# First layer of the routed experts in columns, its weights copied to a fixed ring of two

## The chip, the cores and the metric

One core of one Trainium2 chip. The metric is the device time in microseconds (us) of one execution of the whole kernel. The kernel before took 805.94 us, the median of three runs (803.69 to 806.85).

## The reference, cut to what matters

The kernel computes a gated cross-attention block and then a mixture of experts. The change lies in the mixture. With `xf` the 2048 normalised tokens of 256 numbers, all in fp32:

```
gates = sigmoid(xf @ Wg);  vals, idx = top_k(gates, 2);  vals = vals / vals.sum()
shared = silu(xf @ Ws1) * (xf @ Ws3) @ Ws2
h      = silu(einsum('td,edf->tef', xf, We1)) * einsum('td,edf->tef', xf, We3)
routed = einsum('tef,efd,te->td', h, We2, w)          # 8 experts, f = 512, d = 256
out    = x + tanh(g_ffn) * (shared + routed) / 3
```

Only the two chosen experts of a token count, so the kernel computes `routed` on rows sorted by expert.

## The kernel before, in words

**Stages.** Projections and attention over four batches come first (to about 490 us of the span), then the shared expert over all tokens (`shared_up`, `shared_down`), then the routed part. While the shared expert runs, GpSimd scatters every token row twice to a DRAM table `routed_rows`, sorted by expert, and SyncE loads the weights of all eight experts into SBUF (`w13` holds We1 and We3, `w2` holds We2). The order on every engine is written out by hand, with semaphores.

**The routed part** runs over 39 tiles (`RTILES`) of 128 rows. Each tile belongs to one expert, whose number `emap[t]` is computed on the chip; an engine that needs it loads it into a register (`value_load`) and addresses the weights by it. On TensorE (PE), a tile is this, in this order, pipelined over neighbours (`rt` is the loop's tile):

1. `up(rt+1)`: the first layer. xT, the tile's rows turned to columns (128x128, two pieces k), is the stationary operand; the expert's weights stream, 512 columns at a time: four fp32 matmuls, two for We1 (m=0) and two for We3 (m=1), L1411. The product has rows of tokens: 128 tokens x 512.
2. Between its two halves, `hidden_to_columns(rt)`: four 128x128 transposes turn the hidden rows of the tile before, L1418.
3. `rows_to_columns(rt+2)`: two transposes turn the input rows of the tile after, L1400.
4. `down(rt)`: the second layer, four matmuls of 256 columns, L1425, into PSUM bank 6.

ScalarE (ACT) has, per tile, `tanh` (L672), `copy_hidden` (L677, transposed hidden to SBUF), `copy_rows` (L667, turned rows to SBUF) and `routed_out` (L683, the scaled result). VectorE (DVE) has the two operations of `hidden` (L927, L931). GpSimd (POOL) adds the 128 result rows into the output by an indirect DMA (L1142) and waits for it to land before the next one (`add_rows`); its semaphore `add_turn` lets SyncE load the rows of the tile four further on (L502). 36 of the 39 tiles run in a hardware loop of nine iterations of four tiles (`Fori`, L1487); tiles 36 to 38 follow it unrolled.

An fp32 matmul of the program appears in the trace as two passes, each with a weight load of its own: four matmuls of L1411 are eight weight loads (PEld) and eight matmuls (PE). A transpose is one pass.

`V` is an SBUF buffer; after the attention its first part holds `xr`, the rows that are scattered, and its last part the routing tables, `emap` among them.

Of the kernel before, what the change touches and what calls it, by code (L numbers as in the profile page):

```python
# [26 lines left out]
ALU = mybir.AluOpType  # L27
ACT = mybir.ActivationFunctionType
AX = mybir.AxisListType.X

P = 128
BATCH, SEQ, DM, DC = 4, 512, 256, 128
HEADS, HD = 16, 16
EXPERTS, FF, TOPK = 8, 512, 2
KT = DM // P
QT = SEQ // P
TOK = BATCH * SEQ
NTILE = TOK // P
# [8 lines left out]
XW = DM + 2  # L47
FT = FF // P
# [3 lines left out]
A_BANK = 0  # L52
B_BANK = 4
O_BANK, MISC_BANK = 6, 7
DOWN_BANK = 6

# [9 lines left out]
def build(nc, x, ctx_in, w_proj, w_cross, w_out, part_bias, row_params, Wg, Ws1, Ws3, Ws2, We1, We3, We2, out):  # L68
    with ExitStack() as ctx:
# [3 lines left out]
        def sem(name):  # L73
            return ctx.enter_context(nc.semaphore(name))
# [7 lines left out]
        ps = ctx.enter_context(nc.psum_tensor("ps", [P, 8, 512], F32))  # L82


        ident = sb("ident", [P, P])
# [23 lines left out]
        V = sb("V", [P, BATCH, 2, QT, DM])  # L109
# [26 lines left out]
        w13 = w_e[:, :, 0:2 * KT * FF].rearrange("p e (m k f) -> p e m k f", m=2, k=KT)  # L136
        w2 = w_e[:, :, 2 * KT * FF:].rearrange("p e (f n) -> p e f n", f=FT)
# [6 lines left out]
        def cut2(words):  # L144
            at2[0] += words
            assert at2[0] <= s2_words, at2[0]
            return arena2[:, at2[0] - words:at2[0]]
# [27 lines left out]
        gated = vaug_words[:, 2 * FF:4 * FF].rearrange("p (r f) -> p r f", r=2)  # L175
# [7 lines left out]

        xrow = cut2(4 * XW).rearrange("p (r c) -> p r c", r=4)
        xT = cut2(2 * KT * P).rearrange("p (r k t) -> p r k t", r=2, k=KT)
        hid = cut2(2 * FF).rearrange("p (r f) -> p r f", r=2)
        hT = cut2(2 * FF).rearrange("p (r f t) -> p r f t", r=2, f=FT)
        yout = cut2(2 * DM).rearrange("p (r c) -> p r c", r=2)
        wg_sb = sb("wg_sb", [P, KT, EXPERTS])

        xr = V[:, :, :, :, :].rearrange("p b y q c -> p (b y q c)")[:, 0:NTILE * XW].rearrange(
            "p (n c) -> p n c", n=NTILE)
        rt = V[:, :, :, :, :].rearrange("p b y q c -> p (b y q c)")[:, NTILE * XW:]
        rat = [0]

        def rcut(words):
# [34 lines left out]
        emap = rcut(RTILES).bitcast(I32)  # L231
# [16 lines left out]
        def ahead(name, n):  # L248
            return sem(name), n
# [7 lines left out]
        shared_w_in, expert_w_in = sem("shared_w_in"), sem("expert_w_in")  # L257
# [22 lines left out]
        exp_done, EXP0 = ahead("exp_done", 2)  # L280
        masked = sem("masked")
        av_done, AV0 = ahead("av_done", 16)
        o_copied, OC0 = ahead("o_copied", 1)
# [11 lines left out]
        emap_ready, slots_ready, row_tail = sem("emap_ready"), sem("slots_ready"), sem("row_tail")  # L295
        HALVES = 2
        scattered = [sem(f"scattered{h}") for h in range(HALVES)]
        row_in = [sem(f"row_in{r}") for r in range(4)]
        xt_done = sem("xt_done")
        xT_ready, XT0 = ahead("xT_ready", 1)  # L300
        up_done, UP0 = ahead("up_done", 4)
        tanh_done = sem("tanh_done")
        gated_ready = sem("gated_ready")
        hid_ready, HID0 = ahead("hid_ready", 2)
        ht_done = sem("ht_done")
        hT_ready, HT0 = ahead("hT_ready", 1)
        down_done, DOWN0 = ahead("down_done", 2)
        yout_ready, YO0 = ahead("yout_ready", 2)
        row_out = [sem(f"row_out{r}") for r in range(2)]
# [203 lines left out]
        def _(act):  # L513
# [2 lines left out]
            act.wait_ge(rstd_const, 1)  # L516
            act.copy(warm[:], eps_c[:]).then_inc(table_warm, 1)
            act.dma_start(wproj[:, 1], w_proj[:, 1]).then_inc(proj_in[1], 16)
            for s, n in ((exp_done, EXP0), (o_copied, OC0), (xT_ready, XT0), (hT_ready, HT0)):
                act.sem_inc(s, n)  # L520
            act.wait_ge(bias_in, 16)

# [138 lines left out]
                    router_exp(BATCH)  # L661


            def copy_rows(t, r):
                act.wait_ge(xt_done, t + 1)
                act.wait_ge(up_done, UP0 + 2 * t - 2)
                act.copy(xT[:, r % 2].rearrange("p k t -> p (k t)"), ps[:, 0, 0:DM]).then_inc(xT_ready, 1)  # L667
# [3 lines left out]
                act.wait_ge(hid_ready, HID0 + t - 1)  # L671
                act.activation(th[:, r % 2], ps[:, 1 + r % 2], ACT.Tanh, scale=0.5).then_inc(tanh_done, 1)  # L672

            def copy_hidden(t, r):
                act.wait_ge(ht_done, t + 1)
                act.wait_ge(down_done, DOWN0 + t - 1)
                act.copy(hT[:, r % 2].rearrange("p f t -> p (f t)"), ps[:, 5]).then_inc(hT_ready, 1)  # L677

            def routed_out(rt, r):

                act.wait_ge(down_done, DOWN0 + rt + 1)
                act.wait_ge(add_turn, ADD0 + rt - 1)
                act.activation(yout[:, r % 2], ps[:, DOWN_BANK, 0:DM], ACT.Copy,  # L683
                               scale=xrow[:, r, DM + 1:DM + 2]).then_inc(yout_ready, 1)

            def step(t, r, todo):
                if todo >= 2:
                    tanh(t + 1, r + 1)
                copy_hidden(t, r)
                if todo >= 3:  # L690
                    copy_rows(t + 2, r + 2)

            copy_rows(0, 0)
            copy_rows(1, 1)
            tanh(0, 0)
            for r in range(2):
# [11 lines left out]
        def _(dve):  # L708
# [215 lines left out]
            def hidden(t, r):  # L924
                a, b_ = ps[:, 1 + r % 2], ps[:, 3 + r % 2]
                dve.wait_ge(tanh_done, t + 1)
                dve.scalar_tensor_tensor(out=gated[:, r % 2], in0=th[:, r % 2], scalar=1.0, in1=a, op0=ALU.add,  # L927
                                         op1=ALU.mult).then_inc(gated_ready, 1)
                dve.wait_ge(gated_ready, t + 1)
                dve.wait_ge(up_done, UP0 + 2 * t + 2)  # L930
                dve.tensor_tensor(hid[:, r % 2], gated[:, r % 2], b_, ALU.mult).then_inc(hid_ready, 1)  # L931

            def shared_hidden(c, f):
                i = FT * c + f
# [10 lines left out]
            def shared_out(t):  # L945
                dve.wait_ge(sh_down, t + 1)
                if t >= 2:
                    dve.wait_ge(row_out[t % 2], 16 * (t // 2))
                dve.scalar_tensor_tensor(out=yout[:, t % 2], in0=ps[:, 5 + t % 2, 0:DM], scalar=ffn_c[:, 0:1],
                                         in1=xall[:, t], op0=ALU.mult, op1=ALU.add).then_inc(yout_ready, 1)  # L950
# [16 lines left out]
                        shared_out(QT * (c - 1) + f)  # L967
            for f in range(FT):
                shared_out(QT * (BATCH - 1) + f)
            hidden(0, 0)  # L970
            with dve.Fori(0, (RTILES - 2) // 4) as i:
                for r in range(4):
                    hidden(4 * i + r + 1, r + 1)
            for rt in range((RTILES - 2) // 4 * 4 + 1, RTILES):
                hidden(rt, rt % 4)

# [180 lines left out]
        def _(pe):  # L1157
# [242 lines left out]
                    mm = pe.transpose(ps[:, 0, P * k:P * k + P], xrow[:, r, P * k:P * k + P], ident[:])  # L1400
                mm.then_inc(xt_done, 1)

            def up(t, r, e, turn_hidden=None):

                pe.wait_ge(xT_ready, XT0 + t + 1)
                pe.wait_ge(hid_ready, HID0 + t - 1)
                for m in range(2):
                    if m and turn_hidden:
                        turn_hidden()
                    for k in range(KT):  # L1410
                        mm = pe.matmul(ps[:, 1 + 2 * m + r % 2], xT[:, r % 2, k], w13[:, e, m, k], start=k == 0, stop=k == KT - 1)  # L1411
                    mm.then_inc(up_done, 1)

            def hidden_to_columns(t, r):
                pe.wait_ge(hid_ready, HID0 + t + 1)
                pe.wait_ge(hT_ready, HT0 + t)
                for f in range(FT):
                    mm = pe.transpose(ps[:, 5, P * f:P * f + P], hid[:, r % 2, P * f:P * f + P], ident[:])  # L1418
                mm.then_inc(ht_done, 1)

            def down(t, r, e):
                pe.wait_ge(hT_ready, HT0 + t + 1)
                pe.wait_ge(yout_ready, YO0 + NTILE + t)
                for f in range(FT):
                    mm = pe.matmul(ps[:, DOWN_BANK, 0:DM], hT[:, r % 2, f], w2[:, e, f], start=f == 0, stop=f == FT - 1)  # L1425
                mm.then_inc(down_done, 1)

            def shared_up(c, f):
# [49 lines left out]
            pe.wait_ge(emap_ready, 1)  # L1478
            pe.wait_ge(expert_w_in, 16 * 3 * EXPERTS)
            pe.wait_ge(sh_hid, BATCH * FT)  # L1480
            up(0, 0, pe.value_load(emap[0:1, 0:1], min_val=0, max_val=EXPERTS - 1))
            pe.wait_ge(yout_ready, YO0 + NTILE)

            def expert(rt):
                return pe.value_load(emap[0:1, bass.ds(rt, 1)], min_val=0, max_val=EXPERTS - 1)

            with pe.Fori(0, (RTILES - 2) // 4) as i:  # L1487
                this = expert(4 * i)
                for r in range(4):
                    rt = 4 * i + r  # L1490
                    after = expert(rt + 1)
                    up(rt + 1, r + 1, after, lambda: hidden_to_columns(rt, r))
                    rows_to_columns(rt + 2, (r + 2) % 4, i + 1 + (r + 2) // 4)
                    down(rt, r, this)
                    this = after
            for rt in range((RTILES - 2) // 4 * 4, RTILES):
                if rt + 1 < RTILES:
                    up(rt + 1, rt + 1, expert(rt + 1), lambda: hidden_to_columns(rt, rt))
                else:
                    hidden_to_columns(rt, rt)  # L1500
                if rt + 2 < RTILES:
                    rows_to_columns(rt + 2, (rt + 2) % 4, (rt + 2) // 4 + 1)
                down(rt, rt, expert(rt))
# [50 lines left out]
```

## Time and profile before

| | us |
|---|---|
| median of three runs | 805.94 |
| the profiled execution, its own time | 803.69 |
| its span, first to last instruction | 802.0 |
| PE busy | 769.9 (96%) |
| DVE busy | 425.1 (53%) |
| ACT busy | 393.4 (49%) |
| POOL busy | 236.8 (30%) |
| granted TensorE clock, mean | 0.995 |

Busy time of PE counts from the start of the first of overlapping matmuls to the modelled end of the last, so 96% means that its queue was hardly ever empty, not that it computed at its peak. The span starts with the first instruction; 1.7 us of the execution's time lie around it.

### The profile page before, as it was taken

What the parts mean: (1) busy time and instruction counts of PE and PEld (TensorE: products, weight loads), DVE (VectorE), ACT (ScalarE), POOL (GpSimd) and SP (SyncE); (2) the same over time, 40 slices, a digit from 0 to 9 for tenths busy, and PEclk for the clock granted to TensorE, in tenths of its full rate; (3) what the DMA queues carried; (4) which work ended last, traced back from release to release, by engine and by line L of the source; (5) the groups of instructions that cost most, each with busy time, mean ns of one, the idle gap of its engine ahead of it and who ended that gap; (6) DMA issues with size and microseconds to landing.
All of it is one profiled execution on the core that took longest, in us unless ns stands there. A gap on an engine that the chain in (4) does not pass through costs nothing.

```text
span 802.0 us, 12357 instructions
## 1 busy us (share of the span) xinstructions
PE 769.9 (96%) x4039; PEld 395.7 (49%) x4040; DVE 425.1 (53%) x638; ACT 393.4 (49%) x831; POOL 236.8 (30%) x277
## 2 busy tenths in 40 slices
PE   8999989999999999999999999999999999999993
PEld 4555433433533435343443345557556666666662
DVE  3568887777688776878767026633222222222220
ACT  2553377777577676667767841110233333333331
POOL 3874442211121211312103220572122232322222
PEclk9999999999999999999999999999999999999997
DMA  5895672233434222344300053694123222232321
GB/s 165 268 259 167 187 215 76 76 86 91 107 101 100 63 80 68 102 101 101 82 28 2 9 188 127 193 323 136 26 47 46 46 42 45 45 46 46 46 39 20
DMA packets 60191, 80.06 MB, mean 100 GB/s; under 512 B 8816, under 2 KB 47472, under 8 KB 60144
## 3 DMA queue, kind: packets, MB, share of 16 engines
q1 hardware_dynamic: 52560, 69.58, 31.4%
q0 software_dynamic: 7152, 9.34, 7.2%
q10 hardware_dynamic: 432, 0.53, 0.2%
q8 instruction: 27, 0.44, 0.2%
q14 instruction: 20, 0.16, 0.1%
HBM read 49.86 MB, written 29.56 MB: 99 GB/s over the span
## 4 chain that ended last, share of the span: by engine, by line
PE 81%; DVE 12%; issue 3%; ACT 2%; POOL 1%; DMA 0%; DVEq 0%; POOLq 0%; ACTq 0%
PE ps L1411 17%; PE ps L1273 11%; PE ps L1257 10%; DVE maxes L764 9%; PE ps L1425 8%; PE ps L1238 7%; PE ps L1436 7%; PE ps L1212 4%; PE ps L1445 3%; PE ps L1418 2%; PE ps L1311 2%; PE ps L1287 2%; PE ps L1241 1%; PE ps L1400 1%; ACT arena L587 1%
## 5 line engine op out<-in xcount | busy, mean ns | idle before, releaser
L764 DVE TENSOR_REDUCE maxes<-ps 128x2 f32<-128x1024 f32 (+3 forms) x256 | 252.6, 1021 | 76.6 <-PE ps L1241 40.5
L587 ACT ACTIVATE arena<-ps 128x512 f32<-128x512 f32 (+3 forms) x512 | 239.7, 519 | 94.2 <-PE ps L1257 90.8
L1257 PE MATMUL ps<-arena 98*128 98x512 bf16 (+3 forms) x512 | 168.7, 343 | 4.2 <-ACT arena L587 3.4
L1238 PE MATMUL ps<-arena 96*128 96x512 bf16 (+3 forms) x512 | 156.2, 340 | 6.8 <-DVE maxes L764 6.6
L1411 PE MATMUL ps<-arena 128*128 x312 | 147.2, 595 | 0.1
L1273 PE MATMUL ps<-arena 128*32 128x512 f32 (+3 forms) x1024 | 115.9, 524 | 2.6 <-issue 1.2
L1257 PEld LDWEIGHTS ps<-arena 98*128 98x128 bf16 x512 | 48.5, 97 | 139.7 <-ACT arena L587 122.2
L1142 POOL DMA_INDIRECT out<-arena x39 | 60.6, 1553 | 184.0 <-ACT arena L683 180.9
L927 DVE SCALAR_TENSOR_TENSOR arena<-arena,ps 128x512 f32<-128x512 f32 x39 | 26.8, 687 | 139.0 <-ACT arena L672 139.0
L1088 POOL TENSOR_SCALAR_AFFINE_SELECT arena<-arena 128x512 f32<-128x512 f32 x64 | 40.7, 637 | 134.8 <-ACT arena L587 134.4
L1411 PEld LDWEIGHTS ps<-arena 128*128 128x128 f32 x312 | 55.6, 190 | 42.0 <-issue 40.5
L1425 PE MATMUL ps<-arena 128*128 x312 | 73.9, 380 | 0.8 <-ACT arena L677 0.8
L1238 PEld LDWEIGHTS ps<-arena 96*128 96x128 bf16 x512 | 49.4, 98 | 39.8 <-DVE maxes L764 22.9
L1425 PEld LDWEIGHTS ps<-arena 128*128 128x128 f32 x312 | 56.3, 190 | 7.5 <-issue 1.5
L1436 PE MATMUL ps<-arena 128*128 128x512 f32 x128 | 57.7, 593 | 0.0
L1047 POOL TENSOR_TENSOR arena<-arena 128x256 f32<-128x256 f32 x16 | 11.6, 727 | 151.4 <-DVE arena L783 151.4
L1241 PE MATMUL ps<-causal_b,ident_b 128*128 128x128 bf16 x256 | 52.7, 219 | 0.0
L672 ACT ACTIVATE arena<-ps 128x512 f32<-128x512 f32 x39 | 23.3, 597 | 52.1 <-PE ps L1411 52.1
L1029 POOL TENSOR_TENSOR arena<-arena 128x512 bf16<-128x512 f32 x32 | 36.9, 1157 | 27.7 <-ACT arena L535 26.3
L1212 PE MATMUL ps<-arena 128*128 128x512 f32 x96 | 44.1, 597 | 0.9 <-ACT arena L530 0.8
L683 ACT ACTIVATE arena<-ps,arena 128x256 f32<-128x256 f32 x39 | 18.5, 475 | 52.5 <-PE ps L1425 52.5
L667 ACT COPY arena<-ps 128x256 f32<-128x256 f32 x39 | 14.5, 373 | 60.0 <-PE ps L1400 60.0
(146 smaller groups left out, 746.1 us busy)
## 6 DMA issues: line engine op xcount, KB each, us to landing
stacks<-arena SPq DMA_DIRECT2D x32, 384.0 KB, 3.0
arena<-stacks SPq DMA_DIRECT2D x64, 192.0 KB, 3.5
arena<-in_We SPq DMA_DIRECT2D x24, 512.0 KB, 8.4
arena<-stacks SPq DMA_DIRECT2D x64, 128.0 KB, 3.5
arena<-routed_rows SPq DMA_DIRECT2D x39, 129.0 KB, 2.1
arena<-stacks SPq DMA_DIRECT2D x64, 64.0 KB, 3.6
routed_rows<-pad SPq DMA_DIRECT2D x9, 387.0 KB, 4.4
out<-arena SPq DMA_DIRECT2D x16, 128.0 KB, 2.6
```

The source lines that it names most:

```text
L587: act.activation(prob[:, v % 4, h, q0:SEQ], ps[:, b_bank(b, g, h)[0], q0:SEQ], ACT.Exp, scale=SCALE).then_inc(exp_done, 1)
L764: dve.tensor_reduce(maxes[:, r, y, 2 * pair:2 * pair + 2, qt], ps[:, slot:slot + 2, 0:keys], AX, ALU.max).then_inc(a_maxed, 1)
L1088: pool.affine_select(out=diag, in_=diag, compare_op=ALU.is_ge, fill=0.0, base=0, pattern=[[0, G], [1, P]], channel_multiplier=-1).then_inc ...
L1142: pool.indirect_dma_start(out=out[:, :], out_offset=bass.IndirectOffsetOnAxis(ap=xrow[:, r, DM:DM + 1].bitcast(mybir.dt.uint32), axis=0), ...
L1212: mm = pe.matmul(bank, wproj[:, t, k, P * half:P * half + P], xnT[:, k], start=k == 0, stop=k == KT - 1)
L1238: mm = pe.matmul(ps[:, slot + s, 0:keys], stk[0:ROWS, g, 2 * y, h, P * qt:P * qt + P], stk[0:ROWS, g, 2 * y + 1, h, 0:keys], start=True, s ...
L1241: mm = pe.matmul(ps[:, slot + s, keys - P:keys], ident_b[:], causal_b[:], start=False, stop=True)
L1257: pe.matmul(ps[:, bank, q0:SEQ], stk[0:STACKED, g, 2 * y + 1, h, P * j:P * j + P], stk[0:STACKED, g, 2 * y, h, q0:SEQ], start=True, stop=T ...
L1273: mm = pe.matmul(ps[32 * h:32 * h + 32, O_BANK, q0:SEQ], vaug[:, g % 2, v, h], prob[:, v % 4, h, q0:SEQ], start=j == 0, stop=j == QT - 1)
L1411: mm = pe.matmul(ps[:, 1 + 2 * m + r % 2], xT[:, r % 2, k], w13[:, e, m, k], start=k == 0, stop=k == KT - 1)
L1425: mm = pe.matmul(ps[:, DOWN_BANK, 0:DM], hT[:, r % 2, f], w2[:, e, f], start=f == 0, stop=f == FT - 1)
L1436: mm = pe.matmul(ps[:, 1 + 2 * m + i % 2], w13[:, EXPERTS, m, k, P * f:P * f + P], xTs[c][:, k], start=k == 0, stop=k == KT - 1)
```

## The change

The first layer of a routed tile is computed with the operands exchanged: the weights are stationary, in blocks of 128 columns, and xT streams with its 128 columns. The product then has the hidden units as rows and the tokens as columns, which is what the second layer needs, so `hidden_to_columns` and `copy_hidden` go and `hidden` writes hT itself. The weights that are loaded stand at a fixed place: VectorE copies the tile's We1, ScalarE its We3 (128x1024 fp32 each) from `w13` to `w13_now`, a ring of two that lies over `xr` in `V`. So VectorE and ScalarE load the expert's number, and wait, the first time, for the scatter of `xr` and for the expert weights. The second layer's bank becomes 5 and 6 in turn.

```diff
-DOWN_BANK = 6
+DOWN_BANK = 5
...
+        w13_now = V[:, :, :, :, :].rearrange("p b y q c -> p (b y q c)")[:, 0:2 * 2 * KT * FF].rearrange(
+            "p (r m k f) -> p r m k f", r=2, m=2, k=KT)
...
+            def choose_w3(t, r):
+                e = act.value_load(emap[0:1, bass.ds(t, 1)], min_val=0, max_val=EXPERTS - 1)
+                if not (isinstance(t, int) and t < 2):
+                    act.wait_ge(up_done, UP0 + 2 * t - 2)
+                act.copy(w13_now[:, r % 2, 1], w13[:, e, 1]).then_inc(w3_chosen, 1)
+
...
-            def copy_hidden(t, r):
-                act.wait_ge(ht_done, t + 1)
-                act.wait_ge(down_done, DOWN0 + t - 1)
-                act.copy(hT[:, r % 2].rearrange("p f t -> p (f t)"), ps[:, 5]).then_inc(hT_ready, 1)
-
...
             def step(t, r, todo):
+                if todo >= 3:
+                    choose_w3(t + 2, r)
                 if todo >= 2:
                     tanh(t + 1, r + 1)
-                copy_hidden(t, r)
                 if todo >= 3:
                     copy_rows(t + 2, r + 2)
 
+            act.wait_ge(emap_ready, 1)
+            act.wait_ge(expert_w_in, 16 * 3 * EXPERTS)
+            for h in range(HALVES):
+                act.wait_ge(scattered[h], 16 * 2 * NTILE // HALVES)
+            choose_w3(0, 0)
+            choose_w3(1, 1)
             copy_rows(0, 0)
...
-                dve.tensor_tensor(hid[:, r % 2], gated[:, r % 2], b_, ALU.mult).then_inc(hid_ready, 1)
+                dve.tensor_tensor(hT[:, r % 2], gated[:, r % 2], b_, ALU.mult).then_inc(hid_ready, 1)
+
+            def choose_w1(t, r):
+                e = dve.value_load(emap[0:1, bass.ds(t, 1)], min_val=0, max_val=EXPERTS - 1)
+                if not (isinstance(t, int) and t < 2):
+                    dve.wait_ge(up_done, UP0 + 2 * t - 3)
+                dve.tensor_copy(w13_now[:, r % 2, 0], w13[:, e, 0]).then_inc(w1_chosen, 1)
...
             for f in range(FT):
                 shared_out(QT * (BATCH - 1) + f)
+                if f == 1:
+                    dve.wait_ge(emap_ready, 1)
+                    dve.wait_ge(expert_w_in, 16 * 3 * EXPERTS)
+                    for h in range(HALVES):
+                        dve.wait_ge(scattered[h], 16 * 2 * NTILE // HALVES)
+                if f in (1, 2):
+                    choose_w1(f - 1, f - 1)
             hidden(0, 0)
+            choose_w1(2, 0)
             with dve.Fori(0, (RTILES - 2) // 4) as i:
                 for r in range(4):
                     hidden(4 * i + r + 1, r + 1)
+                    choose_w1(4 * i + r + 3, r + 3)
...
-            def up(t, r, e, turn_hidden=None):
+            def up(t, r):
 
                 pe.wait_ge(xT_ready, XT0 + t + 1)
                 pe.wait_ge(hid_ready, HID0 + t - 1)
                 for m in range(2):
-                    if m and turn_hidden:
-                        turn_hidden()
-                    for k in range(KT):
-                        mm = pe.matmul(ps[:, 1 + 2 * m + r % 2], xT[:, r % 2, k], w13[:, e, m, k], start=k == 0, stop=k == KT - 1)
+                    pe.wait_ge(w3_chosen if m else w1_chosen, t + 1)
+                    for f in range(FT):
+                        for k in range(KT):
+                            mm = pe.matmul(ps[:, 1 + 2 * m + r % 2, P * f:P * f + P], w13_now[:, r % 2, m, k, P * f:P * f + P],
+                                           xT[:, r % 2, k], start=k == 0, stop=k == KT - 1)
                     mm.then_inc(up_done, 1)
 
-            def hidden_to_columns(t, r):
+            def down(t, r, e):
                 pe.wait_ge(hid_ready, HID0 + t + 1)
-                pe.wait_ge(hT_ready, HT0 + t)
+                pe.wait_ge(yout_ready, YO0 + NTILE + t - 1)
                 for f in range(FT):
-                    mm = pe.transpose(ps[:, 5, P * f:P * f + P], hid[:, r % 2, P * f:P * f + P], ident[:])
-                mm.then_inc(ht_done, 1)
-
-            def down(t, r, e):
-                pe.wait_ge(hT_ready, HT0 + t + 1)
-                pe.wait_ge(yout_ready, YO0 + NTILE + t)
-                for f in range(FT):
-                    mm = pe.matmul(ps[:, DOWN_BANK, 0:DM], hT[:, r % 2, f], w2[:, e, f], start=f == 0, stop=f == FT - 1)
+                    mm = pe.matmul(ps[:, DOWN_BANK + r % 2, 0:DM], hT[:, r % 2, P * f:P * f + P], w2[:, e, f],
+                                   start=f == 0, stop=f == FT - 1)
                 mm.then_inc(down_done, 1)
```

How the change moves instructions, at two places. PE, one tile inside the hardware loop, before: the register operations (ISA, REGISTER_ALU) set the expert's address for L1411, and the transposes of L1418 stand between the halves.

```order
L1405 REGISTER_ALU
L1411 ISA
L1411 MATMUL ps<-arena 128x512
L1411 ISA
L1411 MATMUL ps<-arena 128x512
L1418 MATMUL ps<-ident,arena 128x128 x4
L1411 ISA
L1411 MATMUL ps<-arena 128x512
L1411 ISA
L1411 MATMUL ps<-arena 128x512
L1400 MATMUL ps<-ident,arena 128x128 x2
L1423 REGISTER_ALU
```

The same place of the changed kernel (its L1436 is the first layer, L1425 `rows_to_columns`, L1444 the second layer, L1505 the load of the expert's number, which here only the second layer uses):

```order
L1505 TENSOR_LOAD V
L1505 ISA x2
L1430 REGISTER_ALU
L1436 MATMUL ps<-arena,V 128x128 x16
L1425 MATMUL ps<-ident,arena 128x128 x2
L1442 REGISTER_ALU
L1444 ISA
L1444 MATMUL ps<-arena 128x256
```

Four matmuls of 512 columns and four transposes became sixteen matmuls of 128 columns without register operations; the load of the number now stands ahead of the first layer's wait for xT. In the trace's terms the loop body of four tiles went from 242 of PE's instructions to 381 (two loads and two matmuls for an fp32 matmul, one of each for a transpose).

ScalarE, one tile inside the loop, before:

```order
L670 REGISTER_ALU
L672 ACTIVATE arena<-ps 128x512
L677 COPY arena<-ps 128x512
L665 REGISTER_ALU
L666 ISA
L667 COPY arena<-ps 128x256
L683 ACTIVATE arena<-ps,arena 128x256
```

and in the changed kernel (L670 is the weight copy, L680 tanh, L675 `copy_rows`, L686 `routed_out`):

```order
L667 TENSOR_LOAD V
L667 ISA x2
L669 ISA
L670 ISA
L670 COPY V<-arena 128x1024
L678 REGISTER_ALU
L680 ACTIVATE arena<-ps 128x512
L673 REGISTER_ALU
L675 COPY arena<-ps 128x256
L686 ACTIVATE arena<-ps,arena 128x256
```

A copy of 512 elements behind tanh went, and a number's load and a copy of 1024 elements ahead of tanh came.

## Rows read from the trace of the kernel before

**Rows 1.** Page, busy time by engine; and the windows view of 36 routed tiles.

```profile
PE 769.9 (96%) x4039; PEld 395.7 (49%) x4040; DVE 425.1 (53%) x638; ACT 393.4 (49%) x831; POOL 236.8 (30%) x277
...
569.55:780.25 210.70, 210.61 (x794) 129.05 (x792) 49.49 (x72) 69.14 (x144) 55.93 (x36) 1.00 0.28 44
```

**Rows 2.** Groups of instructions, 569.55 to 780.25 us: busy us, mean ns | idle before.

```profile
L1411 PE MATMUL ps<-arena 128*128 x289 | 136.8, 595 | 0.1
L1425 PE MATMUL ps<-arena 128*128 x289 | 68.5, 379 | 0.0
L1142 POOL DMA_INDIRECT out<-arena x36 | 55.9, 1554 | 172.6 <-ACT arena L683 172.6
...
L927 DVE SCALAR_TENSOR_TENSOR arena<-arena,ps 128x512 f32<-128x512 f32 x36 | 24.7, 687 | 131.6 <-ACT arena L672 131.6
...
L1418 PE MATMUL ps<-ident,arena 128*128 128x128 f32 x144 | 21.6, 273 | 0.0
L672 ACT ACTIVATE arena<-ps 128x512 f32<-128x512 f32 x36 | 21.5, 597 | 46.5 <-PE ps L1411 46.5
...
L683 ACT ACTIVATE arena<-ps,arena 128x256 f32<-128x256 f32 x36 | 17.1, 475 | 46.1 <-PE ps L1425 46.1
```

**Rows 3.** Timeline of one routed tile: start us, length us, engine, line.

```profile
682.66 0.60 PE L1418 MATMUL ps<-ident,arena 128*128 128x128 f32 x4
...
682.99 0.30 PEld L1411 LDWEIGHTS ps<-arena 128*128 128x128 f32 x2
683.10 1.88 PE L1411 MATMUL ps<-arena 128*128 x4
683.43 0.58 ACT L677 COPY arena<-ps 128x512 f32<-128x512 f32 x1
...
684.82 0.38 PE L1400 MATMUL ps<-ident,arena 128*128 128x128 f32 x2
...
684.93 1.60 PEld L1425 LDWEIGHTS ps<-arena 128*128 128x128 f32 x8
685.03 1.89 PE L1425 MATMUL ps<-arena 128*128 x8
...
685.31 0.37 ACT L667 COPY arena<-ps 128x256 f32<-128x256 f32 x1 [1.30 <-PE ps L1400]
...
686.76 1.88 PE L1411 MATMUL ps<-arena 128*128 x4
...
688.48 0.60 PE L1418 MATMUL ps<-ident,arena 128*128 128x128 f32 x4
```

**Rows 4.** Timeline of the router's matmuls: 8 columns each, full fp32 loads.

```profile
492.45 1.85 PE L1329 MATMUL ps<-wg_sb,arena 128*128 128x8 f32 x16
492.45 1.75 PEld L1329 LDWEIGHTS ps<-wg_sb,arena 128*128 128x128 f32 x15 [0.24 <-issue]
```

**Rows 5.** Timeline where the shared expert ends and the routed part begins.

```profile
556.55 0.48 DVE L949 SCALAR_TENSOR_TENSOR arena<-ps,ffn_c,xall 128x256 f32<-128x256 f32 x1 [1.24 <-PE ps L1445]
...
558.50 0.48 DVE L949 SCALAR_TENSOR_TENSOR arena<-ps,ffn_c,xall 128x256 f32<-128x256 f32 x1 [1.47 <-DMA out<-arena]
...
560.24 5.37 PE L1411 MATMUL ps<-arena 128*128 x12
```

**Rows 6.** Timeline of the end: tiles 37 and 38.

```profile
784.12 1.89 PE L1425 MATMUL ps<-arena 128*128 x8
...
787.32 1.55 POOL L1142 DMA_INDIRECT out<-arena  x1 [4.05 <-ACT arena L683]
...
791.97 1.55 POOL L1142 DMA_INDIRECT out<-arena  x1 [3.10 <-DMA out<-arena]
```

**Rows 7.** PE's loads of an expert's number, L1485: duration ns min/median/max.

```profile
L1485 PEldq FUSED_REGOPS  x86: 46/151/156, 561.3 to 785.5; - x86
L1485 PEldq TENSOR_LOAD <-V x50: 297/302/579, 561.0 to 785.1; - x50
```

**Rows 8.** DMA queues, 555 to 590 us: packets, MB, share; a queue that brings instructions.

```profile
q8 instruction: 2, 0.03, 0.3%
```

More of the change, by code:

```diff
@@ L185, in build @@
         xT = cut2(2 * KT * P).rearrange("p (r k t) -> p r k t", r=2, k=KT)
-        hid = cut2(2 * FF).rearrange("p (r f) -> p r f", r=2)
-        hT = cut2(2 * FF).rearrange("p (r f t) -> p r f t", r=2, f=FT)
+        hT = cut2(2 * FF).rearrange("p (r c) -> p r c", r=2)
+        cut2(2 * FF)
         yout = cut2(2 * DM).rearrange("p (r c) -> p r c", r=2)
@@ L193, in build @@
         rt = V[:, :, :, :, :].rearrange("p b y q c -> p (b y q c)")[:, NTILE * XW:]
+        w13_now = V[:, :, :, :, :].rearrange("p b y q c -> p (b y q c)")[:, 0:2 * 2 * KT * FF].rearrange(
+            "p (r m k f) -> p r m k f", r=2, m=2, k=KT)
+        assert 2 * 2 * KT * FF <= NTILE * XW
         rat = [0]
@@ L298, in build @@
         row_in = [sem(f"row_in{r}") for r in range(4)]
+        w1_chosen, w3_chosen = sem("w1_chosen"), sem("w3_chosen")
         xt_done = sem("xt_done")
@@ L304, in build @@
         hid_ready, HID0 = ahead("hid_ready", 2)
-        ht_done = sem("ht_done")
-        hT_ready, HT0 = ahead("hT_ready", 1)
         down_done, DOWN0 = ahead("down_done", 2)
@@ L518, in _ @@
             act.dma_start(wproj[:, 1], w_proj[:, 1]).then_inc(proj_in[1], 16)
-            for s, n in ((exp_done, EXP0), (o_copied, OC0), (xT_ready, XT0), (hT_ready, HT0)):
+            for s, n in ((exp_done, EXP0), (o_copied, OC0), (xT_ready, XT0)):
                 act.sem_inc(s, n)
@@ L682, in routed_out @@
                 act.wait_ge(add_turn, ADD0 + rt - 1)
-                act.activation(yout[:, r % 2], ps[:, DOWN_BANK, 0:DM], ACT.Copy,
+                act.activation(yout[:, r % 2], ps[:, DOWN_BANK + r % 2, 0:DM], ACT.Copy,
                                scale=xrow[:, r, DM + 1:DM + 2]).then_inc(yout_ready, 1)
             def step(t, r, todo):
+                if todo >= 3:
+                    choose_w3(t + 2, r)
                 if todo >= 2:
                     tanh(t + 1, r + 1)
-                copy_hidden(t, r)
                 if todo >= 3:
                     copy_rows(t + 2, r + 2)
+            act.wait_ge(emap_ready, 1)
[4 more added lines that the diff above has]
+            choose_w3(1, 1)
             copy_rows(0, 0)
@@ L1480, in _ @@
             pe.wait_ge(sh_hid, BATCH * FT)
-            up(0, 0, pe.value_load(emap[0:1, 0:1], min_val=0, max_val=EXPERTS - 1))
+            up(0, 0)
             pe.wait_ge(yout_ready, YO0 + NTILE)
@@ L1487, in _ @@
             with pe.Fori(0, (RTILES - 2) // 4) as i:
-                this = expert(4 * i)
                 for r in range(4):
                     rt = 4 * i + r
-                    after = expert(rt + 1)
-                    up(rt + 1, r + 1, after, lambda: hidden_to_columns(rt, r))
+                    this = expert(rt)
+                    up(rt + 1, r + 1)
                     rows_to_columns(rt + 2, (r + 2) % 4, i + 1 + (r + 2) // 4)
                     down(rt, r, this)
-                    this = after
             for rt in range((RTILES - 2) // 4 * 4, RTILES):
                 if rt + 1 < RTILES:
-                    up(rt + 1, rt + 1, expert(rt + 1), lambda: hidden_to_columns(rt, rt))
-                else:
-                    hidden_to_columns(rt, rt)
+                    up(rt + 1, rt + 1)
                 if rt + 2 < RTILES:
```

## The prediction

> **What bounds the kernel now.** The page comes first: PE is busy for 96% of the span and no other engine for more than 53%. Then the windows view of the routed part: over 36 tiles PE is busy for 210.61 of 210.70 us, at a granted clock of 1.00, which is the 2.4 GHz level, and no other engine for more than a third [rows 1]. So here a tile costs what PE's stream costs, 210.70 / 36 = 5.85 us. The groups of instructions give the members: L1411 has 8 passes a tile (289 in 36 tiles), L1425 8, L1418 4 [rows 2]. Their durations (595, 379, 273 ns) overlap and are no price. The price is the distance from start to start, which the timeline gives [rows 3]: (1.88 - 0.595) / 3 = 0.429 us for a pass of 512 columns, (1.89 - 0.379) / 7 = 0.216 for 256, (0.60 - 0.273) / 3 = 0.109 for a transpose. Hence 8 x 0.429 + 6 x 0.109 + 8 x 0.216 = 5.81, and from 682.66 to 688.48 the timeline shows 5.82. Over 36 tiles that is 209.5 of the 210.7 us. The other 1.2 us are lost where the loop turns round: PE's sequencer waits there for `copy_hidden` (ends at 684.01, while L1425 starts at 685.03), so it is only 1.0 us ahead, and the branch and two loads of an expert's number (0.30 us each, and register operations of some 0.15) use that up [rows 3, 7].
>
> **The change, part by part.**
>
> *First layer, the term that decides.* Each of 39 tiles had 8 passes of 512 columns, 3.43 us. It gets 16 matmuls, 32 passes of 128 columns, each with a full fp32 weight load. No row before shows such a chain; two neighbours bound it. A transpose streams 128 fp32 columns and stands at 0.109 us, so a pass is not cheaper. A full fp32 load is priced by the router, whose matmuls have 8 columns and hide nothing: fifteen loads in 1.75 us, each of about 0.19, stand (1.75 - 0.19) / 14 = 0.111 us apart [rows 4]. If load and stream overlap, a pass costs the longer, 0.111; if not, the sum, 0.220. Three rows say that they overlap. Eight loads of L1425 lie under passes of 256 columns that stand at 0.216, which is what the columns need by themselves: half of 0.429 is 0.215. And two places show the new case itself once each: a full load under a stream of 128 columns. The load for L1411 starts at 682.99 under the last transpose, and its matmul starts at 683.10; the load for L1425 starts at 684.93 under the second transpose of L1400, its matmul at 685.03 [rows 3]. So I take 0.111: 32 x 0.111 = 3.56, **0.13 more a tile, 5 us in 39 tiles**. The ends are 0.109 (2.3 us in all) and 0.220.
>
> Against that stands a rule of the Trainium skill ("TensorE: Matmul & The Clock Gate", Part 3, "The mechanism"): a weight load overlaps matmuls in flight only if it goes to another row group. By it every pass of the new chain would cost load plus stream. The rows of L1425, whose loads and streams use all 128 rows, do not agree with it; it is a rival below.
>
> *Transposes of the hidden rows.* 4 x 0.109 = 0.436 us a tile leave PE. Those of tile 38 do not count (see the end), so 38 x 0.436 = **16.6 us less**.
>
> *The loop's turn.* The wait on `copy_hidden` goes. `down` now waits for a hidden tile that is ready before PE starts the first layer ahead of it. The wait that is left is xT: `copy_rows` ends at 685.68, a good 1.0 us before L1411 starts at 686.76 [rows 3]. It is as close as the old one, but the load of the number now stands ahead of that wait, and behind it come 16 matmuls without register operations. So nothing need run dry: **1.2 us less**, at worst 0.
>
> *What ScalarE does instead.* Take the start of up(t+1) as 0 and a tile as 5.5 us. `routed_out` of the tile before ends at about 0.2 + 0.48 = 0.7. Loading the number costs about 0.5 [rows 7]; the copy of 1024 elements at most twice the 0.58 of the copy of 512 [rows 3], so it ends by 2.4. Behind it on this engine is tanh, due at 2.0 when the first half is done: now at 2.4 to 3.0, for which DVE waits. Then `copy_rows`, whose transposes are done only at about 4.1, as before. So the copy delays only tanh, by 0.4; the hidden tile is ready at about 4.6, and `down` wants it more than a tile later. The weights themselves are wanted two tiles after the place they overwrite came free. ScalarE is busy for about 0.48 + 1.16 + 0.60 + 0.37 + 0.5 = 3.1 of 5.5 us.
>
> *What VectorE does more.* Two operations of 0.687 and a copy of 1024, at most two of the 0.687 [rows 2], and a number: 3.2 of 5.5 us. The copy follows `hidden`, and the next tanh comes 3 us after that. Cost 0; the cover is PE's stream.
>
> *The start.* DVE does two copies between the last `shared_out`. After the one that ends at 557.03 the first copy ends by 558.9, so the next, at 558.50 before, comes 0.4 late and the last some 1.5 late [rows 5]. PE waits for the last only behind up(0), which runs from 560.24 to 563.8. ScalarE has nothing to do from 550 on and finishes its two copies before the first turned rows exist at 558.4. Cost 0, at worst 2.
>
> *POOL, SyncE and the end.* One add to the next takes 791.97 - 787.32 = 4.65 us, landing included [rows 6], so POOL's chain fits into 5.5 and SyncE's row loads, which follow it, keep their distance. After `down(37)` (starts at 784.12) the end hangs on the add of tile 37 and then 4.65 us on that of tile 38. So what tile 38 saves, its transposes and a wait, brings nothing.
>
> Sum: 5 - 16.6 - 1.2 = -12.8 us. Against the profiled execution, 803.69, that gives 791; that run was the fastest of the three, and from the median of 805.94 it gives **793**, my forecast. A measurement of this kernel can tell about 0.5% (4 us) from no change.
>
> **The rivals.**
>
> *Loads not hidden: slower.* If a pass of 128 columns does not cover its load, a pass costs 0.111 + 0.109 = 0.220, the first layer 7.0 us: 39 x 3.6 - 17.8 = +123 us, near 928. The point from which it decides is (3.43 + 0.44 + 0.03) / 32 = 0.122 us a pass; beyond it the change loses. For it speaks only that load and stream are equally long, with nothing to spare, in a chain of 32 where the rows show single ones. Against it speak the three places above. 5%. This is also what the rule of the Trainium skill quoted above would make of the time.
>
> *Another engine sets the pace: no gain, or slower.* Place: ScalarE between `routed_out` and `copy_rows`, or POOL's adds. ScalarE's row has 1.1 us to spare before `copy_rows` is due and PE 1.0 behind that; number and copy would have to cost over 2 us more than taken. POOL has 5.5 - 4.65 = 0.85 to spare; if VectorE's SBUF copies hold it up by 1.2 us an add, a tile is back at 5.85 and the time at about 805. Against it: POOL's add starts 1.3 us after `routed_out` does, some 1.5 into the tile, and the copy on VectorE comes later, at 4.5 or so. 6%, half of it within 0.5%, half slower.
>
> *Instructions late.* The loop's body grows from 242 to 381 instructions of PE. An instruction queue still brings two packets between 555 and 590 us, in the loop's first pass [rows 8], and in the rest of the loop the same view shows none. If the longer body had to be brought again at each of 8 turns, and each cost up to the 4.65 us of the one DMA round trip that the rows show, that would be +37 - 13, near 830; PE's queue would hide part. 2%. The Trainium skill ("Runtime: NRT & Kernel Launch", "Instruction fetch mechanics") says that a taken branch out of a window of two pages of 256 instructions forces a fetch; 381 instructions can stand in two such pages or in three.
>
> **How the numbers follow.** The forecast has 85%. No change has 5%: half of the second rival, and a pass at about 0.12. Slower has 10%: 5 for the loads, 2 for the instructions, 3 for another engine. The range: a pass at 0.109 and the fastest run give 803.69 - 15.6 = 788; a pass at 0.116, no gain at the loop's turn and the slowest run give 806.85 - 5.7 = 801. I take 787 to 800. The slower cases lie far off and are left out, as they hold no more than 2 in 10.
>
> **What would show it.** In the profile after: the first layer's passes 0.111 us apart (0.109 to 0.112) and its loads as well; a tile of 5.51 us, the same at the loop's turn; PE without idle time from 560 on; no wait of PE on the weight copies; add after add over 5.4 us apart with POOL still waiting for ScalarE. Passes beyond 0.122, or a PE that waits for ACT or DVE at the first layer, would make it wrong.

## The result and the profile after

The changed kernel takes 794.17 us (median of 4 runs, 791.86 to 796.52) against 806.25 us for the kernel before in the same session (803.69 to 806.85): ratio 0.9859, 95% interval 0.9831 to 0.9887. The span of the profiled execution went from 802.0 to 790.1 us.

The page's busy time by engine after the change, beside that of [rows 1]:

```profile
PE 756.9 (96%) x4819; PEld 462.7 (59%) x4820; DVE 452.4 (57%) x678; ACT 412.4 (52%) x832; POOL 236.4 (30%) x277
```

The windows view of 35 routed tiles after the change (us; busy time of PE, PEld, DVE, ACT, POOL; clock; DMA share; GB/s):

```profile
569.72:762.86 193.14, 193.14 (x1471) 185.92 (x1470) 72.43 (x105) 84.20 (x140) 54.35 (x35) 1.00 0.31 47
```

193.14 / 35 = 5.518 us a tile, with the turns of the loop in it, against 5.85 [rows 1]. PE has no idle time in it, and its weight loads (PEld) are now nearly as busy as its matmuls: 185.92 us of 193.14, where 129.05 of 210.70 were before.

The timeline of one tile after the change, from one second layer (L1444) to the next; L1436 is the first layer, L1425 `rows_to_columns`, L670 and L947 the two weight copies:

```profile
683.88 1.89 PE L1444 MATMUL ps<-arena 128*128 x8
...
684.80 0.70 DVE L947 COPY V<-arena 128x1024 f32 x1 [0.25 <-issue]
685.39 3.76 PEld L1436 LDWEIGHTS ps<-arena,V 128*128 128x128 f32 x32
685.60 3.73 PE L1436 MATMUL ps<-arena,V 128*128 128x128 f32 x32
...
686.61 1.05 ACT L670 COPY V<-arena 128x1024 f32 x1 [0.33 <-issue]
687.08 1.55 POOL L1167 DMA_INDIRECT out<-arena  x1 [3.96 <-ACT arena L686]
687.59 0.60 ACT L680 ACTIVATE arena<-ps 128x512 f32<-128x512 f32 x1
...
689.17 0.38 PE L1425 MATMUL ps<-ident,arena 128*128 128x128 f32 x2
...
689.39 1.89 PE L1444 MATMUL ps<-arena 128*128 x8
```

A matmul here has 0.275 us, so the 32 passes stand (3.73 - 0.275) / 31 = 0.1115 us apart, and so do the loads, (3.76 - 0.192) / 31 = 0.115 with the one that waits behind the tile before. The first layer takes 689.17 - 685.60 = 3.57 us (8 x 0.429 = 3.43 before), the second layer and the turned rows what they took before [rows 3]; the transposes of the hidden rows are gone. 3.57 + 0.22 + 1.73 = 5.52.

One thing is new, at the end. PE's timeline around the loop's exit:

```profile
761.13 1.89 PE L1444 MATMUL ps<-arena 128*128 x8
762.86 3.73 PE L1436 MATMUL ps<-arena,V 128*128 128x128 f32 x32
766.43 0.38 PE L1425 MATMUL ps<-ident,arena 128*128 128x128 f32 x2
767.10 1.99 PE L1444 MATMUL ps<-arena 128*128 x8 [0.29 <-issue]
```

The second layer of tile 36 starts 767.10 - 761.13 = 5.97 us after that of tile 35, 0.45 late. Behind the loop `expert(rt)` stands after the first layer, and the view of L1505's instructions between 755 and 772 us shows that the first of its loads was issued at 766.1, 1.0 us ahead of the matmuls that need it:

```profile
L1505 PEldq TENSOR_LOAD <-V x3: 299/302/303, 766.1 to 771.8; - x3
```

**Where the 11.9 us of the span come from.** The first layer starts at 560.62 instead of 560.24 (0.4 later); from there to the last add of POOL (L1142 at 791.97 [rows 6], L1167 at 780.17 after) it is 219.55 instead of 231.73 us, 12.2 less. These are 36 distances of second layers at 5.82 [rows 3] against 35 at 5.518 and one at 5.97 (10.4), eight turns of the loop (1.2) and the first and last tiles (0.6).

### The profile page after: what moved, and what is told of

Same layout as the page of the kernel before. It is cut to its first block, busy times and chain, and to the rows that moved or that the text cites. A ratio compares the mean times of both kernels' runs of the same rounds, so it can differ in the third digit from the quotient of the medians.

```text
span 790.1 us, 14121 instructions
## 1 busy us (share of the span) xinstructions
PE 756.9 (96%) x4819; PEld 462.7 (59%) x4820; DVE 452.4 (57%) x678; ACT 412.4 (52%) x832; POOL 236.4 (30%) x277
## 4 chain that ended last, share of the span: by engine, by line
PE 79%; DVE 12%; issue 3%; ACT 2%; POOL 1%; DMA 1%; DVEq 0%; POOLq 0%; ACTq 0%
PE ps L1436 18%; PE ps L1298 11%; PE ps L1282 10%; DVE maxes L774 9%; PE ps L1444 8%; PE ps L1263 7%; PE ps L1456 7%; PE ps L1237 4%; PE ps L1465 4%; PE ps L1336 2%; PE ps L1312 2%; PE ps L1266 1%; PE ps L1425 1%; ACT arena L589 1%; PE ps L1187 1%
## 5 line engine op out<-in xcount | busy, mean ns | idle before, releaser
L1436 PEld LDWEIGHTS ps<-arena,V 128*128 128x128 f32 x1248 | 145.2, 192 | 1.9
L1436 PE MATMUL ps<-arena,V 128*128 128x128 f32 x1248 | 145.5, 275 | 0.0
L1167 POOL DMA_INDIRECT out<-arena x39 | 60.6, 1553 | 171.9 <-ACT arena L686 169.0
L1444 PE MATMUL ps<-arena 128*128 x312 | 73.7, 380 | 0.3 <-issue 0.3
L1444 PEld LDWEIGHTS ps<-arena 128*128 128x128 f32 x312 | 56.3, 190 | 6.6 <-issue 0.5
L670 ACT COPY V<-arena 128x1024 f32 x39 | 40.7, 1045 | 18.3 <-issue 15.6
L686 ACT ACTIVATE arena<-ps,arena 128x256 f32<-128x256 f32 x39 | 18.5, 474 | 55.0 <-PE ps L1444 55.0
L675 ACT COPY arena<-ps 128x256 f32<-128x256 f32 x39 | 14.5, 372 | 55.4 <-PE ps L1425 55.4
```

The lines of the kernel that those rows point to most:

```text
L670: act.copy(w13_now[:, r % 2, 1], w13[:, e, 1]).then_inc(w3_chosen, 1)
L1167: pool.indirect_dma_start(out=out[:, :], out_offset=bass.IndirectOffsetOnAxis(ap=xrow[:, r, DM:DM + 1].bitcast(mybir.dt.uint32), axis=0), ...
L1436: mm = pe.matmul(ps[:, 1 + 2 * m + r % 2, P * f:P * f + P], w13_now[:, r % 2, m, k, P * f:P * f + P], xT[:, r % 2, k], start=k == 0, stop= ...
L1444: mm = pe.matmul(ps[:, DOWN_BANK + r % 2, 0:DM], hT[:, r % 2, P * f:P * f + P], w2[:, e, f], start=f == 0, stop=f == FT - 1)
```

## Experiments

Three theories stood against each other: the gain is PE time, passes of 0.111 us in and transposes out; the gain is the chain from transposes over a copy to the second layer that went; and the weight copies or POOL set a bound of their own. The distance of two second layers in the loop is the measure, since it repeats to 0.01 us in a profile, while the runs of one kernel spread over up to 6 us.

### The changed kernel again

No edit.

> The changed kernel once more, on the chip of the next three, as their base. Theory (PE's stream of passes sets the routed part, a pass of 128 columns costs the 0.111 us of its weight load): a tile of 5.52 us at every place of the loop, 11 to 13 us less than the kernel before. Rival (the gain was a lucky draw of the runs): within 4 us of the kernel before.

793.92 us, ratio 0.9859 (0.9817 to 0.9901); all distances in the loop 5.52 us. The gap at tile 36 was 0.91 us here. It is the base of the next three.

### Half of the streamed columns

```diff
-  mm = pe.matmul(ps[:, 1 + 2 * m + r % 2, P * f:P * f + P], w13_now[...], xT[:, r % 2, k], ...)
+  mm = pe.matmul(ps[:, 1 + 2 * m + r % 2, P * f:P * f + P // 2], w13_now[...], xT[:, r % 2, k, 0:P // 2], ...)
```

> The first layer streams 64 of xT's 128 columns, with the same 32 weight loads a tile; the other 64 tokens of each tile get no first layer, so work is left out. Theory (the load sets the price of a pass): passes stay 0.111 us apart, a tile stays at 5.52 us, the time within 1 us of the changed kernel. Rival (the stream of 128 columns sets it, the load hides): a pass falls towards 0.055 to 0.08 us, a tile by 1 to 1.8 us, the time by 40 to 70 us.

PE's timeline of one tile:

```profile
704.61 1.89 PE L1444 MATMUL ps<-arena 128*128 x8
706.33 3.68 PE L1436 MATMUL ps<-arena,V 128*128 128x64 f32 x32
709.85 0.39 PE L1425 MATMUL ps<-ident,arena 128*128 128x128 f32 x2
710.08 1.89 PE L1444 MATMUL ps<-arena 128*128 x8
```

With 0.273 us for a matmul the passes stand (3.68 - 0.273) / 31 = 0.110 us apart. A tile takes 5.472 us, 0.046 less; the time is 790.96 us, 3 less than the base, of which 39 x 0.046 = 1.8 are tiles and 0.7 a smaller gap at tile 36 (0.22 us). Half of the columns buys 0.0014 us a pass, so the stream does not set its price, and the rival is out. The bound of 1 us that I gave was a little too tight.

That leaves the weight load, or a fixed price for issuing a load and a matmul whatever they carry. The trace of the kernel before has a chain that speaks against the second: bf16 matmuls of 128 columns, each with a weight load of its own, at a granted clock of 1.00.

```profile
75.92 0.22 PE L1238 MATMUL ps<-arena 96*128 96x128 bf16 x1
...
76.33 0.22 PE L1241 MATMUL ps<-causal_b,ident_b 128*128 128x128 bf16 x1
```

These are the first and the eighth, (76.33 - 75.92) / 7 = 0.059 us apart. So a load and a matmul can be issued in 0.059 us, and the 0.110 us of the fp32 pair with 64 columns comes with its fp32 load, as the theory has it.

### No weight copies

```diff
-                    choose_w3(t + 2, r)
+                    pass
...
-            choose_w1(2, 0)
...
-                    choose_w1(4 * i + r + 3, r + 3)
...
-                    pe.wait_ge(w3_chosen if m else w1_chosen, t + 1)
+                    pe.wait_ge(w3_chosen if m else w1_chosen, min(t + 1, 2) if isinstance(t, int) else 2)
```

> VectorE and ScalarE copy the expert weights for tiles 0 and 1 only, and load no number for the others: all tiles compute with these two experts' weights in the first layer, so the choice of expert is left out there. Theory (copies lie beside PE's stream): no change against the changed kernel, within 1 us, PE's passes still 0.111 us apart; tanh starts 0.4 us earlier in the tile. Rival (the copies cost, through ScalarE's order or through SBUF traffic against PE's reads): 4 us or more less.

792.63 us against 793.92 of the base, whose runs spread from 791.34 to 795.21. PE's timeline (L1442 and L1434 are its second and first layer, L1423 the turned rows):

```profile
683.60 1.89 PE L1442 MATMUL ps<-arena 128*128 x8
685.33 3.73 PE L1434 MATMUL ps<-arena,V 128*128 128x128 f32 x32
688.90 0.38 PE L1423 MATMUL ps<-ident,arena 128*128 128x128 f32 x2
689.12 0.38 PE L1442 MATMUL ps<-arena 128*128 x1
```

The first layer is the same 3.57 us and the tile the same 5.52: the copies, and the loads of the number ahead of them, cost nothing. Without the copies tanh starts 1.98 to 2.07 us after the first layer in all 39 tiles. With them, in the profile of the changed kernel, it does so in 30 tiles, and 2.28 to 2.34 us after it in the other nine, one in each pass of ScalarE's loop. So the shift of 0.4 us that I expected hardly exists in most tiles and is 0.3 us in nine, and PE waits for it in none. The gap at tile 36 was absent here.

### Four transposes back

```diff
                 for m in range(2):
+                    if m:
+                        for f in range(FT):
+                            pe.transpose(ps[:, 7, P * f:P * f + P], wp_sb[:, f % 2, 0:P], ident[:])
                     pe.wait_ge(w3_chosen if m else w1_chosen, t + 1)
```

> Four transposes a tile are put back between the halves of the first layer, of fixed data into an unused PSUM bank; nobody waits for them. Theory (the gain is PE time of the transposes): a tile 0.44 us longer, 5.96 us, 39 of them 17 us more than the changed kernel, some 5 us slower than the kernel before. Rival (the gain is the chain transposes - copy to SBUF - second layer that went, not their PE time): under 4 us more.

PE's timeline, from one second layer (L1447) to the next:

```profile
684.95 1.89 PE L1447 MATMUL ps<-arena 128*128 x8
686.68 1.95 PE L1439 MATMUL ps<-arena,V 128*128 128x128 f32 x16
688.46 0.60 PE L1435 MATMUL ps<-ident,wp_sb 128*128 128x128 f32 x4
688.90 1.95 PE L1439 MATMUL ps<-arena,V 128*128 128x128 f32 x16
690.69 0.38 PE L1425 MATMUL ps<-ident,arena 128*128 128x128 f32 x2
690.90 0.81 PE L1447 MATMUL ps<-arena 128*128 x3
```

A tile takes 5.955 us. The time is 810.89 us, 17.0 more than the base, 39 x 0.437, and ratio 1.0076 (1.0049 to 1.0102) to the kernel before. The gap at tile 36 was absent here too. Nobody waits for these transposes, so the chain plays no part: their PE time is the gain, and without it the change would lose.

### Short passes alone

```diff
-                    for k in range(KT):
-                        mm = pe.matmul(ps[:, 1 + 2 * m + r % 2], xT[:, r % 2, k], w13[:, e, m, k], ...)
+                    for f in range(FT):
+                        for k in range(KT):
+                            mm = pe.matmul(ps[:, 1 + 2 * m + r % 2, P * f:P * f + P], xT[:, r % 2, k], w13[:, e, m, k, P * f:P * f + P], ...)
```

> The kernel before with the first layer cut into passes of 128 columns and nothing else: xT stays the stationary operand and is loaded 32 times a tile, the weights stream by the register's address, the transposes stay. Theory (such a pass costs the 0.111 us of its load, whatever the operands' roles): a tile 0.14 us longer than 5.82, 5.96 us, 39 of them 5 us more than before, as long as PE's sequencer keeps up with 16 register operations of 0.12 us a tile; if it does not, the passes come in gaps and a tile takes 6.2 us or more. Rival (the price of the pass comes from the operands' roles or places): passes at 0.109 or beyond 0.115 us.

PE's timeline (L1412 first layer, L1420 the transposes, L1427 second layer):

```profile
681.01 1.89 PE L1427 MATMUL ps<-arena 128*128 x8
682.74 1.95 PE L1412 MATMUL ps<-arena 128*128 x16
684.52 0.60 PE L1420 MATMUL ps<-ident,arena 128*128 128x128 f32 x4
684.96 1.95 PE L1412 MATMUL ps<-arena 128*128 x16
686.75 0.38 PE L1400 MATMUL ps<-ident,arena 128*128 128x128 f32 x2
686.96 0.60 PE L1427 MATMUL ps<-arena 128*128 x2
```

(1.95 - 0.275) / 15 = 0.112 us a pass, a tile of 5.955 us, and 811.07 us, 6.8 more than before (ratio 1.0069, 1.0042 to 1.0095), where 39 x 0.135 = 5.3. So the price belongs to the short pass, not to the roles of the operands, and 16 register operations a tile do not hold PE up. The two runs are the two halves of the change: short passes +5 to 7 us, transposes -17.

### The loop of the kernel before, unrolled on PE

```diff
-            with pe.Fori(0, (RTILES - 2) // 4) as i:
+            for i in range((RTILES - 2) // 4):
```

> The kernel before with PE's loop of nine iterations unrolled; the loops of the other engines stay. Theory (the 1.2 us of the loop's turn are branch and number loads while the sequencer is only 1.0 us ahead): at the place of the turn only the branch and one of two number loads go, so the eight long tiles shrink from 5.91 to 6.17 to 5.82, 1 us in all, unless the longer program has to be fetched in time. Rival (the turn's loss comes from another engine's loop): the long tiles stay.

All 36 distances are 5.82 us; the eight of 5.91 to 6.17 are gone, 1.2 us. The first turn's place in the kernel before, 6.17 us from one second layer to the next:

```profile
585.28 1.89 PE L1425 MATMUL ps<-arena 128*128 x8
...
591.45 1.89 PE L1425 MATMUL ps<-arena 128*128 x8
```

and in this run, 5.82 us:

```profile
584.66 1.89 PE L1425 MATMUL ps<-arena 128*128 x8
...
590.48 1.89 PE L1425 MATMUL ps<-arena 128*128 x8
```

The other engines kept their loops, so the loss was PE's own. By the clock it is 802.53 against 804.31 us, ratio 0.9983 (0.9963 to 1.0004): not told from no change.

### Every copy twice

```diff
                 if not (isinstance(t, int) and t < 2):
                     act.wait_ge(up_done, UP0 + 2 * t - 2)
+                if not (isinstance(t, int) and t < 2):
+                    act.wait_ge(w3_chosen, t)
+                    act.copy(more_w3, w13[:, 0, 1])
                 act.copy(w13_now[:, r % 2, 1], w13[:, e, 1]).then_inc(w3_chosen, 1)
```

and the same on VectorE for We1.

> The changed kernel with a second copy of 128x1024 ahead of each weight copy from tile 2 on, on VectorE and on ScalarE, of fixed data to a place of its own. Theory (both engines have slack): ScalarE's tanh starts 1 us later in the tile, VectorE has 0.7 us more, no change of the time, within 1 us. Rival (VectorE's SBUF copies hold up POOL's descriptor work, or ScalarE has no slack): POOL's adds over 1.6 us each or a tile beyond 5.6 us, 4 us or more.

Timeline (L1443 first layer, L953 and L954 VectorE's two copies, L673 and L674 ScalarE's, L684 tanh, L1174 POOL's add):

```profile
681.45 3.73 PE L1443 MATMUL ps<-arena,V 128*128 128x128 f32 x32
681.49 0.69 DVE L953 COPY V<-arena 128x1024 f32<-128x1024 f32 x1 [0.23 <-issue]
...
682.10 0.69 DVE L954 COPY V<-arena 128x1024 f32 x1
682.49 1.04 ACT L673 COPY arena<-arena 128x1024 f32<-128x1024 f32 x1 [0.37 <-issue]
682.93 1.55 POOL L1174 DMA_INDIRECT out<-arena  x1 [3.98 <-ACT arena L690]
683.44 1.04 ACT L674 COPY V<-arena 128x1024 f32 x1
684.39 0.59 ACT L684 ACTIVATE arena<-ps 128x512 f32<-128x512 f32 x1
```

tanh starts 684.39 - 681.45 = 2.94 us into the tile instead of 2.0, and the tile stays at 5.52 (the next first layer is at 686.97). 794.05 us, ratio 0.9876 (0.9848 to 0.9903). ScalarE and VectorE have room. POOL's add keeps its 1.55 us beside ScalarE's two copies. Beside VectorE's it is not tested: they end at 682.79, ahead of the add at 682.93, and in none of the 39 tiles do the two overlap, here or in the changed kernel. So that half of the rival does not arise in this order of work, and whether such copies would hold up an add stays open.

### The number's load ahead, and PE's loop unrolled

In the first, for the three tiles behind the loop:

```diff
+                this = expert(rt)
                 if rt + 1 < RTILES:
                     up(rt + 1, rt + 1)
...
-                down(rt, rt, expert(rt))
+                down(rt, rt, this)
```

> The changed kernel, with the number's load of the three tiles behind the loop moved ahead of their first layer, as it is in the loop. Theory (PE stood 0.45 us at the second layer of tile 36 because the load was issued only 1 us ahead of it): the gap goes, 0.4 us less, too little for the runs' spread but visible in the distance of the second layers of tiles 35, 36 and 37: 5.52 instead of 5.97 us. Rival (the gap comes from fetching instructions at the loop's exit): it stays.

Second layers of tiles 35 and 36 at 762.40 and 767.92:

```profile
762.40 1.89 PE L1444 MATMUL ps<-arena 128*128 x8
...
767.92 1.89 PE L1444 MATMUL ps<-arena 128*128 x8
```

5.52 us apart: the gap is closed. 791.58 us, ratio 0.9836 (0.9820 to 0.9852). It is the fastest of the kernels that compute the whole, but its interval overlaps that of the changed kernel, and the gap is all that the profile lets it gain. The place of the load alone did not explain the gap, though: it was 0.45 us in one execution of the changed kernel, 0.91 in another, 0.22 with half of the columns, 0.1 with the doubled copies and none without copies or with the four transposes back, while the load stood in the same place each time. In all of them the view of DMA queues shows one instruction packet around the loop's exit; for the changed kernel, 755 to 775 us:

```profile
q8 instruction: 1, 0.02, 0.4%
```

So the second run took PE's loop away in the changed kernel, as in the run on the kernel before, and left the load behind the first layer.

> The changed kernel with PE's loop of nine iterations unrolled, the number's load of the last three tiles still behind their first layer. Theory (the gap of 0.45 us ahead of the second layer of tile 36, which run e7 closed, begins with a pause of PE's sequencer at the loop's exit, where an instruction packet is brought): without an exit there is no pause, the second layers of tiles 35 to 37 stand 5.52 and 5.4 us apart, the rest as in the changed kernel. Rival (the place of the number's load alone makes the gap): a gap of 0.4 us or more at tile 36 stays.

PE's timeline of tiles 35 to 38 (second layer L1444, first L1436):

```profile
760.78 1.89 PE L1444 MATMUL ps<-arena 128*128 x8
...
766.30 1.89 PE L1444 MATMUL ps<-arena 128*128 x8
768.03 3.73 PE L1436 MATMUL ps<-arena,V 128*128 128x128 f32 x32
771.60 3.62 PE L1444 MATMUL ps<-arena 128*128 x16
```

5.52 and 5.30 us: no gap, with the load where it was. 793.23 us, the median of only two runs, ratio 0.9855 (0.9786 to 0.9924): not told from the changed kernel.

The records of PE's sequencer, the part that feeds its queue, say why. Behind the exit it passes the wait of L1423 ahead of the last turned rows; the load of the number, L1505, is its next record, with only the two transposes in between. For the changed kernel, where the load came at 766.1:

```profile
L1423 PEldq EVENT_SEMAPHORE  x1: 51/51/51, 764.4 to 764.4; - x1
```

and for the unrolled run:

```profile
L1423 PEldq EVENT_SEMAPHORE  x1: 51/51/51, 764.1 to 764.1; - x1
...
L1505 PEldq TENSOR_LOAD <-V x1: 298/298/298, 764.3 to 764.3; - x1
```

1.7 us between the two against 0.2. In the changed kernel the instruction packet started at 763.60 and took 1.24 us, and the load followed 1.29 us after its end. In the five other runs with an exit and this pause (the changed kernel again, half of the columns, no copies, doubled copies, the load ahead) the next record also comes 1.32 us after the packet's end. The longer the pause, the larger the gap: loads that start 4.66, 4.75, 4.81 and 5.00 us after the second layer of tile 35 go with gaps of 0.02, 0.1, 0.22 and 0.45 us. The gap of 0.91 goes with a start at 5.19 and a load that itself took 0.58 us instead of 0.30. With the four transposes back the packet had landed 2.2 us before the sequencer passed L1423, and there was neither pause nor gap, though the exit and the late load were both there. With the load ahead the pause is there (1.5 us) and PE's queue covers it.

So the gap takes a packet that lands late at the exit and, behind it, a load that is needed at once. The unrolled run brings 11 such packets between 600 and 755 us, and PE does not pause for them. That the pause at the exit is a wait for its packet rests on the timing in seven profiles; no run moved the packet alone.

## Why the prediction held, and where it missed

*What bounds the kernel.* Right: the routed part is PE's stream, before and after; tiles of 5.82 and 5.518 us are sums of pass prices to 0.01 us.

*The first layer.* Right: 0.111 us a pass was taken from the router's loads, 0.1115 measured, in a chain of 32 (and of 16 in the run on the kernel before). 39 x 0.136 = 5.3 us, 5 said. That the stream does not set it is shown by the run with half the columns, and that it is no fixed price of issuing by the bf16 passes at 0.059. The rule of the Trainium skill ("TensorE: Matmul & The Clock Gate", Part 3, "The mechanism"), that a load overlaps matmuls in flight only for another row group, does not agree with the trace: load and stream of 128 fp32 columns over all 128 rows stand 0.1115 us apart, not the sum of 0.220. The same section also lets a load into the background weight buffer be pulled ahead of matmuls in flight, and with that the trace would agree.

*The transposes.* Right: 0.436 us a tile said, 0.437 by putting them back, 17.0 us of time for 39 tiles against 16.6 said for 38.

*The loop's turn.* Right in size, 1.2 us, and in place: the changed kernel has 5.518 at every turn, and unrolling PE's loop in the kernel before gives the same 1.2. That it was the wait on `copy_hidden` that left the sequencer too little lead is argued, as no run took that wait away alone.

*ScalarE and VectorE.* Right that they cost nothing. The copies were priced from above: ScalarE's takes 1.045 us (1.16 at most said), VectorE's 0.695 (1.37 at most). tanh was said to come 0.4 late; it comes when it came without the copies in 30 tiles and 0.3 late in nine. POOL sets no pace either: it waits 3.96 us for ScalarE ahead of its add in the timeline above.

*The start.* Right: no wait of PE on the first copies. The last `shared_out` behind them, said to come 1.5 us late, came 0.4 late (560.61 against 560.22), no later than PE's own stream.

*What was missed: the way out of the loop.* The sum let nothing run dry on PE after the loop's turns were gone. The three tiles behind the loop got their number's load after the first layer, where the loop has it ahead, as the kernel's text shows, and a late instruction packet at the exit came on top: 0.45 us in the profiled execution. The rival on late instructions looked at the eight turns, where nothing happened, and not at the exit, where a packet is brought.

*The sum.* -12.8 said, -11.9 in the spans: 0.45 for that gap, 0.4 for a later start of the routed part, the rest rounding. The start of the routed part differs from kernel to kernel by up to 5 us (560.24 us before, 565.1 in the run with short passes alone) without any edit ahead of it; this is why single spans tell less than the distances in the loop. A lower clock goes with it: in the run with short passes alone the granted clock was 0.98 from 80 to 150 us and 0.99 from 300 to 500 us, where the profile of the kernel before has 1.00 in both. Why it fell there is not known.

## What to carry to other kernels

Price PE's work by the distance from start to start of its passes, one price for each kind, and take the price of a short pass from wherever the trace has full weight loads under almost no columns. Exchanging the operands so that the product comes out in the layout that the next matmul needs pays as soon as the transposes that it saves cost more than the weight loads that it adds, here 0.44 against 0.14 us a tile; copies that feed the new stationary operand are free while their engines idle. And read the code behind a hardware loop as well as the loop: what is issued just in time there is exposed when the exit's instructions land late.

## What the runs showed that I had not expected

VectorE copies 128x1024 fp32 within SBUF in 0.695 us, as long as it takes for a two-operand step of 512 elements from PSUM (0.687), and ScalarE takes 1.045 us for the same copy. A pass of 64 columns costs 0.110 us and one of 128 columns 0.1115, so columns up to 128 are almost free once a full fp32 load comes with each. And a hardware loop with 389 records of PE in a pass (381 by the count of the prediction) turned eight times without any loss, while leaving it, with a late load behind it, cost between nothing and 0.91 us, by when one instruction packet landed.
